# A four-layer graph network on one core: the first layer's identity term moved from VectorE and TensorE to GpSimd

### What does this kernel compute?

```python
h = maximum(ln(x), 0)                      # layer 0
A_hat = adj + eye(4096)
d = A_hat.sum(axis=1) ** -0.5
x = x + (d[:, None] * A_hat * d[None, :] @ h) @ W0.T + b0
h = maximum(ln(x), 0)                      # layer 1: agg = adj @ h, a message, a GRU cell
x = x + gru(relu((adj @ h) @ Wmsg.T + bmsg), h)
h = maximum(ln(x), 0)                      # layer 2: adj and adj.T, each scaled by its row sums
x = x + (adj / rowsum) @ h @ Win + (adj.T / colsum) @ h @ Wout
h = maximum(ln(x), 0)                      # layer 3: a*adj + (1-a)*eye, scaled by its row sums
x = x + relu(inv_deg * (a * adj + (1 - a) * eye) @ h @ W3.T + b3)
```

### What does the change do?

GpSimd adds an identity matrix to the two 128x128 diagonal blocks of each of the 16 diagonal units that the first layer multiplies, in place, after the unit's landing and ahead of ScalarE's cast. The first layer's `own`, `turn_self` and `add_own` are gone. GpSimd, which ran all its powers in one row, now walks the units as the other engines do: the parts' powers at their places, the additions two units ahead of the unit, the reciprocal deviations at theirs. The column sums (`"cols"`, taken by ScalarE with the cast) of the diagonal units are taken at a later visit of these units, in the pass of the second layer, as they must not hold the identity; the list of visits is written as data (`PASSES`) with the same order.

```diff
+def own_term(g, j, products):
+
+    return g == j and L0 in products
...
+        first = products != [L2T] and not own_term(g, j, products) and (g, j) not in seen
+        if first:
+            seen.add((g, j))
+        out.append((g, j, products, "cols" if first else ""))
...
+OWN_TERM = [u for u, load in enumerate(LOADS) if own_term(load[0], load[1], load[3])]
...
-OWN_AT, ADD_OWN_AT = {L0: -2, L1: 1, L3: -2}, (3, 1)
+OWN_AT = {L1: 1, L3: -2}
+ADD_OWN_AT = (3, 1)
...
+OWN_TERM_AHEAD = 2
...
-SELF = (L0, L1, L3)
+SELF = (L1, L3)
...
-            for n, (g, _) in enumerate(PARTS):
+            def part_scale(n):
+
+                g, _ = PARTS[n]
                 pool.wait_ge(part_ready, n + 1)
...
-            for k in range(len(NORM_OF)):
-                reciprocal_std(k)
+
+            def add_own_term(unit):
+
+                g, j, k, _, _ = LOADS[unit]
+                pool.wait_ge(landed[SLOT[unit]], 16 * landings(unit))
+                if LOADS[unit][4] == "held":
+                    pool.wait_ge(dve_folds, 2 * VU)
+                for jb in range(JB):
+                    at = jb * GC + (k * JB + jb) * P
+                    here = landed_in(unit)[:, at:at + P]
+                    last = nc.gpsimd.tensor_tensor(here, here, ident[:, :], ALU.add)
+                last.then_inc(own_term_in, 1)
+
+            pool.wait_ge(consts, 4)
+            for unit in range(UNITS + TAIL):
+                for n in range(len(PARTS)):
+                    if unit == PART_SUM[n]:
+                        part_scale(n)
+                for u in OWN_TERM:
+                    if unit == u - OWN_TERM_AHEAD:
+                        add_own_term(u)
+                for e in EPILOGUES:
+                    if e.p in NORM and unit == e.start + STATS_AT[e.p][1]:
+                        reciprocal_std(before(e, NORM))
...
                 act.wait_ge(landed[SLOT[unit]], 16 * landings(unit))
+                if unit in OWN_TERM:
+                    act.wait_ge(own_term_in, OWN_TERM.index(unit) + 1)
                 wait(act, pe_unit, s - SPLIT + 1)
...
-                if r.p in (L0, L3):
-                    dve.wait_ge(self_added, before(r.epilogue, (L0, L3)) + 1)
+                if r.p == L3:
+                    dve.wait_ge(self_added, before(r.epilogue, (L3,)) + 1)
...
-                if e.p in (L0, L3) and at == ADD_OWN_AT[e.run.has_partial]:
+                if e.p == L3 and at == ADD_OWN_AT[e.run.has_partial]:
                     add_own(e)
```

More of the change, by code:

```diff
@@ L3 @@
 from contextlib import ExitStack
+import itertools
 N = 4096
@@ L59, in sweep @@
     return out
+PASSES = [[(2, 2, [0]), (3, 3, [0]), (2, 3, [0]), (1, 1, [0]), (1, 3, [0, 1]), (1, 2, [0, 1]), (0, 3, [0, 1]), (0, 2, [0, 1]), (0, 1, [0, 1])], [(3, 2, [1]), (2, 1, [1]), (0, 0, [1]), (2, 3, [1]), (1, 1, [1]), (1, 0, [1]), (2, 2, [1]), (2, 0, [1, 2]), (3, 0, [1, 2]), (3, 3, [1]), (3, 1, [1, 2])], [(3, 0, [3]), (3, 1, [3]), (3, 2, [3]), (2, 0, [3]), (2, 1, [3]), (3, 3, [3]), (2, 2, [3]), (3, 2, [2]), (3, 3, [2]), (2, 3, [3]), (2, 1, [2]), (2, 2, [2]), (2, 3, [2, 4]), (1, 0, [3]), (1, 1, [3]), (1, 2, [3]), (1, 3, [3]), (1, 3, [2, 4]), (1, 2, [2, 4]), (1, 0, [2]), (1, 1, [2]), (0, 0, [3]), (0, 1, [3]), (0, 2, [3]), (0, 3, [3]), (0, 3, [2, 4]), (0, 2, [2, 4]), (0, 1, [2, 4]), (0, 0, [2])], [(3, 3, [4]), (3, 2, [4]), (3, 1, [4]), (1, 1, [4]), (3, 0, [4]), (1, 0, [4]), (0, 0, [4]), (2, 1, [4]), (2, 2, [4]), (2, 0, [4])]]
@@ L82, in visits @@
-    out += [(g, j, [L3], "") for g, j in ((3, 3), (3, 2), (3, 1), (1, 1), (3, 0), (1, 0), (0, 0),
-                                          (2, 1), (2, 2), (2, 0))]
+    out, seen = [], set()
+    for g, j, products in itertools.chain(*PASSES):
+        first = products != [L2T] and not own_term(g, j, products) and (g, j) not in seen
+        if first:
+            seen.add((g, j))
+        out.append((g, j, products, "cols" if first else ""))
     return out
@@ L90 @@
 UNITS = len(LOADS)
+OWN_TERM = [u for u, load in enumerate(LOADS) if own_term(load[0], load[1], load[3])]
+assert all(LOADS[u][3] == [L0] and LOADS[u][4] in ("", "held") for u in OWN_TERM)
 ALL = sorted((g, j, k) for g in range(NG) for j in range(NG) for k in range(VU))
@@ L147, in same_kind_before @@
     return sum(load[4] == LOADS[unit][4] for load in LOADS[:unit])
-PASS_ENDS = [SWEEP] + [SWEEP + VU * visits for visits in (9, 20, len(VISITS) - 10, len(VISITS))]
+PASS_ENDS = [SWEEP + VU * sum(len(p) for p in PASSES[:n]) for n in range(len(PASSES) + 1)]
 SAVED_AFTER = {(L1, 3, 2)}
@@ L180, in runs @@
         r.has_partial = r.final and len(same) > 1
+        assert len(same) <= 2
     freed = [-1, -1]
@@ L193 @@
 RUNS = runs()
-TURN_AT, PROJECT_AT = {L0: -1, L1: 1, L3: -1}, {L0: 3, L2: 2, L2T: 2, L3: 3}
-MSG_AT, GATES_AT, MIX_AT = 2, (4, 6), 11
-TAKE_AT, SCALE_AT, HIGH_AT = 2, {L2: 5, L2T: 5, L3: 6}, {L0: 7, L1: 16, L2: 12}
-ACT_NORM_AT = {L1: (16, 16), L2: (10, 11)}
-ACT_MSG_AT, ACT_GATES_AT, ACT_NEW_AT = 4, (6, 9), (7, 10)
-OWN_AT, ADD_OWN_AT = {L0: -2, L1: 1, L3: -2}, (3, 1)
-RESIDUAL_AT = {L0: 5, L1: 13, L2: 6, L2T: 6, L3: 7}
-STATS_AT, NORM_AT, LOW_AT = {L0: (5, 5), L1: (13, 14), L2: (7, 8)}, {L0: 6, L1: 15, L2: 9}, {L0: 8, L1: 17, L2: 13}
-DVE_NEW_AT, DVE_MIX_AT = (6, 9), (8, 11)
+TURN_AT = {L1: 1, L3: -1}
+PROJECT_AT = {L0: 3, L2: 2, L2T: 2, L3: 3}
+MSG_AT = 2
+GATES_AT = (4, 6)
+MIX_AT = 11
+TAKE_AT = 2
+TAKE_LATER = {}
+SCALE_AT = {L2: 5, L2T: 5, L3: 6}
+HIGH_AT = {L0: 7, L1: 16, L2: 12}
+ACT_NORM_AT = {L1: (16, 16), L2: (10, 11)}
+ACT_MSG_AT = 4
+ACT_GATES_AT = (6, 9)
+ACT_NEW_AT = (7, 10)
+OWN_AT = {L1: 1, L3: -2}
+ADD_OWN_AT = (3, 1)
+RESIDUAL_AT = {L0: 5, L1: 13, L2: 6, L2T: 6, L3: 7}
+STATS_AT = {L0: (5, 5), L1: (13, 14), L2: (7, 8)}
+NORM_AT = {L0: 6, L1: 15, L2: 9}
+LOW_AT = {L0: 8, L1: 17, L2: 13}
+DVE_NEW_AT = (6, 9)
+DVE_MIX_AT = (8, 11)
+DEGREES_AT = 22
+OWN_TERM_AHEAD = 2
 ROW_STATS_AT = (-1, 2, 0, -3)
@@ L219 @@
 BIAS_AT = [SWEEP + at for at in (26, 24, 8, 10)]
+assert all(BIAS_AT[g] > PART_SUM[LAST_PART[g]] + PART_LOW_AT[LAST_PART[g]] for g in range(NG))
 X_AFTER = (7, 1, 35, 38)
@@ L287, in take_unit @@
 def take_unit(r):
-    return (r.epilogue.start if r.final and r.p != L1 else r.closed) + TAKE_AT
+    start = r.epilogue.start if r.final and r.p != L1 else r.closed
+    return start + TAKE_AT + TAKE_LATER.get((r.p, r.g, r.final), 0)
 ACT_TAKES, DVE_TAKES = takes(False), takes(True)
@@ L429, in build_gnn @@
         fold_summed = sem("fold_summed")
+        own_term_in = sem("own_term_in")
         row_done = sem("row_done")
@@ L764, in own @@
                 layer = LAYER[e.p] % 2
[L765 to L768, removed]
+                dve.wait_ge(h_ready, NORM_OF[LAYER[e.p], e.g] + 1)
                 wait(dve, self_turned, before(e, SELF))
@@ L784, in add_own @@
                     target = y
[L785 to L790, removed]
+                nc.vector.scalar_tensor_tensor(out=target, in0=banks(2), scalar=one_m_a[:, 0:1], in1=target,
+                                               op0=ALU.mult, op1=ALU.add).then_inc(self_added, 1)
             def take(r):
@@ L995, in _ @@
                         add_bias(g)
-                if unit == SWEEP + 22:
+                if unit == SWEEP + DEGREES_AT:
                     degrees()
@@ L1054, in turn_self @@
                 wait(pe, selfT_ready, before(e, (L1,)))
-                wait(pe, self_added, before(e, (L0, L3)))
+                wait(pe, self_added, before(e, (L3,)))
                 wait(pe, z_ready, CH * before(e, (L1,)))
@@ L1069, in project @@
                 pe.wait_ge(rows_saved, NG)
-                if e.p in (L0, L3):
-                    pe.wait_ge(self_added, before(e, (L0, L3)) + 1)
+                if e.p == L3:
+                    pe.wait_ge(self_added, before(e, (L3,)) + 1)
                 source = hsT if e.p == L2 else y
```

### What did one profiled run look like?

One profiled execution on the slowest core, in us unless ns is written; L12 is line 12 of the kernel. 1 busy time (PEld: TensorE's weight loads), 2 busy tenths in 40 slices (PEclk: granted clock), 3 DMA queues, 4 the chain that ended last, 5 costly groups with the idle time before them and its releaser, 6 DMA issues.

```text
span 1132.0 us, 12069 instructions
## 1 busy us (share of the span) xinstructions
PE 1044.4 (92%) x4592; PEld 833.7 (74%) x4592; DVE 821.9 (73%) x825; ACT 682.7 (60%) x806; POOL 73.8 (7%) x46
## 2 busy tenths in 40 slices
PE   1589997989999899999999899999999999999996
PEld 1478875878787777677767688777888788887885
DVE  6577876997565878644669787857648774488996
ACT  2787578544345675645467677757537763477773
POOL 0102032010010100001010100101000100001000
PEclk9999999999999999999999999999999999999999
DMA  9999998756455777634556799868858885599984
GB/s 385 422 422 419 421 411 334 281 202 237 173 186 181 270 299 278 235 138 160 188 205 256 287 364 348 324 239 294 333 177 336 317 345 185 186 330 322 356 308 169
DMA packets 44984, 320.40 MB, mean 283 GB/s; under 512 B 5120, under 2 KB 5376, under 8 KB 6528
## 3 DMA queue, kind: packets, MB, share of 16 engines
q1 hardware_dynamic: 44928, 319.64, 75.3%
HBM read 317.53 MB, written 2.10 MB: 282 GB/s over the span
## 4 chain that ended last, share of the span: by engine, by line
PE 34%; issue 14%; DVE 7%; ACT 5%; DMA 5%; POOL 2%; POOLq 0%; DVEq 0%; ACTq 0%
PE acc L1147 19%; PE acc L1171 10%; DVE a_low L1011 4%; ACT a_high L712 4%; DMA raw<-a_rows 3%; POOL rstd L563 2%; DMA raw<-a_cols 1%; PE E L1074 1%; PE E L1097 1%; PE E L1094 1%; ACT work L590 1%; DVE stats L730 1%; PE E L1101 1%; PE E L1100 1%; DVE mv L736 0%
## 5 line engine op out<-in xcount | busy, mean ns | idle before, releaser
L1011 DVE TENSOR_TENSOR a_low<-raw,a_high 128x2048 fp32r<-128x2048 f32 x250 | 569.6, 2289 | 223.1 <-ACT a_high L712 130.0
L712 ACT CAST a_high<-raw 128x2048 fp32r<-128x2048 f32 x186 | 353.3, 1909 | 191.1 <-PE acc L1171 116.3
L1147 PE MATMUL acc<-a_high,h_high 128*128 128x512 f32 x1280 | 409.5, 401 | 41.3 <-DVE h_low L892 18.3
L1147 PE MATMUL acc<-a_high,h_low 128*128 128x512 f32 x1280 | 399.7, 394 | 0.0
L1171 PE MATMUL acc<-a_low,h_high 128*128 128x512 f32 x1280 | 340.0, 395 | 15.0 <-DVE a_low L1011 14.7
L1147 PEld LDWEIGHTS acc<-a_high,h_high 128*128 128x128 f32 x1280 | 239.1, 190 | 102.5 <-issue 41.6
L1171 PEld LDWEIGHTS acc<-a_low,h_high 128*128 128x128 f32 x1280 | 240.1, 189 | 75.7 <-DVE a_low L1011 26.1
L1147 PEld LDWEIGHTS acc<-a_high,h_low 128*128 128x128 f32 x1280 | 243.4, 190 | 52.4
L707 ACT ACTIVATE a_high<-raw 128x1024 fp32r<-128x1024 f32 x128 | 134.2, 1051 | 85.0 <-PE acc L1171 83.3
L563 POOL TENSOR_TENSOR rstd<-veps,mhalf 128x8 f32<-128x8 f32 x12 | 39.7, 3310 | 791.2 <-DVE veps L739 791.2
L590 ACT ACTIVATE work<-x,shift,rstd 128x128 f32<-128x128 f32 x64 | 26.0, 482 | 26.1 <-DVE shift L752 26.1
(11 more groups left out here) (106 smaller groups left out, 503.3 us busy)
## 6 DMA issues: line engine op xcount, KB each, us to landing
raw<-a_rows SPq DMA_DIRECT2D x186, 1024.0 KB, 5.5
raw<-a_cols SPq DMA_DIRECT2D x89, 1024.0 KB, 5.6
held<-a_rows SPq DMA_DIRECT2D x14, 1024.0 KB, 12.8
held<-a_cols SPq DMA_DIRECT2D x11, 1024.0 KB, 12.4
x<-x_in SPq DMA_DIRECT2D x4, 512.0 KB, 11.8
out<-x SPq DMA_DIRECT2D x4, 512.0 KB, 7.9
par<-params SPq DMA_DIRECT2D x1, 707.5 KB, 14.6
brow<-rows SPq DMA_DIRECT2D x2, 64.0 KB, 12.4
```

The source lines that it names most:

```text
L712: nc.scalar.copy(a_high[:, s % SPLIT, :], landed_in(unit)).then_inc(act_unit, 1)
L1011: nc.vector.tensor_tensor(a_low[:, s % SPLIT, :], new, a_high[:, s % SPLIT, :].bitcast(F32), ALU.subtract).then_inc(dve_unit, 1)
L1147: nc.tensor.matmul(acc[:, r.bank, bass.ts(c, BANK)], part[:, b, :], a_high[:, slot, column(jb, c)], start=unit == r.first and jb == 0 and ...
```

### What were the times without the change?

| | before |
|---|---|
| median of 3 runs | 1132.6 us (1132.13 to 1134.21) |
| profiled execution, own time | 1133.95 us |
| span of the profiled execution | 1132.0 us |
| PE busy | 1044.4 us (92%) |
| DVE (VectorE) busy | 821.9 us (73%) |
| ACT (ScalarE) busy | 682.7 us (60%) |
| POOL (GpSimd) busy | 73.8 us (7%) |
| DMA, the first 190 us | about 410 GB/s, 99% to 100% busy |

### What was expected?

TensorE's products were taken to bound the kernel, with the input chain at the sweep's end and VectorE deciding where the change acts. Some 5 us gained and 5 us lost cancel: 1132.5 us, range 1127 to 1138.5.

### What happened to the run time?

Slower: a run takes 0.64% more time than it did.

The changed kernel took 1139.57 us (median of 4 runs, 1138.25 to 1139.97) against 1132.37 us before (4 runs): ratio 1.0064, 95% interval 1.0041 to 1.0087. It is slower by about 7 us.

A forecast was written before the change was run, and what follows sets the result against it.

The forecast's parts named there:

- The place and the order of the loss: End of the sweep: ScalarE casts unit (3,3,1) ahead of the last head, which starts near 195, 5 us late.
- The size of the loss, 5 us: End of the sweep: the last part's head starts 5 us late and TensorE's gap of 5.44 us grows by as much.
- two pairs of additions ahead of the cast of (3,3,1): GpSimd behind the scale power, at 191.6: about 1.5 us of adds, so the cast begins at 193.1.
- The rival, 1139 us: GpSimd's adds queue behind VectorE's 2.29 us subtractions, several diagonal units come late: 1139 us; chance of slower 0.36.
- The gain, 5 us: Removed transposes and VectorE adds: 1.6 us plus about 3.4 us, together some 5 us off the path.
- The transposes of groups 1 and 0: TensorE was busy there, so removing their eight transposes each takes 0.8 us off the path twice: 1.6 us.
- VectorE's removed additions: Groups 2 and 3: three of four adds fall in VectorE's dense stretch, about 3.4 us at 1.14 us pitch.
- TensorE's wait, which was to become shorter: TensorE's 2.37 us wait before 235.88 should shorten through VectorE's removed adds; no separate size given.

### Why was the prediction wrong?

The prediction was no change, 1132.5 us in a range of 1127 to 1138.5: a loss of 5 us at the end of the sweep against a gain of 5 us from the removed work. The kernel took 1139.57 us, ratio 1.0064. **The main cause is GpSimd's additions at the eight diagonal units right behind the sweep (the first pass over the matrix):** ScalarE's casts wait for them, the normalization of the last part of the input waits behind one of these casts, and TensorE restarted 6.8 us later. With those eight left out the kernel stood at 1.0009 of the kernel before, with all sixteen units' additions left out at 0.9991. So the eight cost 6.2 us, the other eight 2.0 us, and what the change removes is worth 1 us, each good to 1 to 3 us. Loss and gain were both mis-sized, in the same direction.

- *The place and the order of the loss: right.* It was said that the last part's head (its normalization on ScalarE) would start 5 us late, as it stands behind the cast of unit (3,3,1), the second 1 MB piece of the last diagonal block, whose addition GpSimd makes only after the part's powers. The head went from 190.04 to 196.88 us, TensorE's restart from 195.67 to 202.51. With the head moved one unit earlier on ScalarE, ahead of that cast, the restart came at 198.34 us.
- *The size of the loss, 5 us: too small.* The restart moved by 6.84 us. The sum began at the old start of GpSimd's power, 185.29 us; that power began at 187.97 us. The prediction named the addition to unit (3,3,0) ahead of it, but gave it no time: that pair of additions took 2.69 us, to 187.87. It also left out that the first units' additions delay casts and subtractions and thereby the power's input, which came at 187.90 us. In the other direction, it put 1.5 us for two pairs of additions ahead of the cast of (3,3,1); no run shows that term, as the cast came behind one pair, 0.9 us after the powers. And it left out the units (1,1) altogether, where an addition took 2.35 us and a cast waited 4.27 us for GpSimd.
- *The rival, 1139 us: its number came about, but its mechanism is a part only.* It let additions queue behind VectorE's subtractions. They do: up to 2.55 us instead of 0.45. But GpSimd writes of 0.95 us in their place, which the subtractions did not lengthen, still left the kernel at 1.0048. In the traces the stretch from the sweep's end to the restart was 19.5 us without additions, 22.2 with a signal of 0.1 us per unit in their place, 24.0 with the writes and 25.8 with the additions: 2.7 us for order, 1.8 for GpSimd's time, 1.8 for the hold. By time the same steps (0.9991, 1.0001, 1.0048, 1.0064) are 1.1, 5.3 and 1.8 us, each good to 2 to 3 us. How the 8 us divide among the three stays open.
- *The gain, 5 us: the step that failed most.* It came out at 1 us. The transposes of groups 1 and 0 gave 0.9 us each in most traces, as said. VectorE's removed additions were put at 3.4 us. In the trace without any addition VectorE reached the variance of group 3, the first group to finish, 2.0 us sooner behind the restart than before (29.3 against 31.3 us), so a part of that came; but 0.5 us was lost again at once, and TensorE's wait, which was to become shorter, grew from 2.37 to 3.99 us, while the one ahead of it shrank from 1.21 to 0.51. VectorE's removed addition for group 2 had run just while GpSimd computed the power of group 3's variance; in its place came a subtraction that held the power up, 3.64 us instead of 1.64, and the normalization waited for it: it began 3.9 us behind the variance instead of 3.4. With one VectorE copy from PSUM put back there, the power took 1.64 us, the normalization began after 3.4 us and the wait was 2.37 us. What that is worth in time the medians do not settle (0.9979 with the copy, 0.9991 without, intervals overlapping), so where the rest of the missing 4 us went stays open.
- *The clock: left out of the sum, but not what made the gap dearer.* From 196 to 205 us the granted clock was 0.69 before, with TensorE busy all 9.00 us, and 0.51 after, the 1.2 GHz level, with TensorE busy for 2.49 us; from 205 to 225 us it was 1.00 and 0.96, with TensorE busy for 19.63 and 20.00 us. TensorE had stood idle for 5.44 and 11.08 us. So in both kernels the gap was followed by products at half rate, at a cost of some 2.8 us before and 2.0 us after (estimates: busy time times the missing share of the clock). Later the clock was 0.79 before and 0.82 after from 232 to 240 us, and 1.00 and 0.80 from 240 to 250 us, where the changed kernel had a second wait, of 2.49 us.

### What carries over to other kernels?

A cheap step moved to an idle engine is not free when it stands between a landing and the first use: price the engine's whole program order there, above all what it must finish first, and what stands behind the waiting step on the next engine. Try the position of the step's neighbours as well as the step, since here moving one ScalarE step by one unit took back 4.2 of the 6.8 us by which the restart was late (in the kernel's time 2.6 us, with overlapping intervals). And before counting the removal of work as gain, look at which instruction moves up into its place and what that one disturbs.

### What did the runs show of the hardware?

A GpSimd addition of 128x128 takes 0.45 us alone and up to 2.55 us when VectorE subtracts two SBUF operands at the same time. A power of 128x8 took 3.64 us when such a subtraction had begun just ahead of it (225.52 and 225.67 us), and 1.64 us when a VectorE copy from PSUM had (224.86 and 225.03 us); there a subtraction that began at 226.00 us, while the power ran, took its usual 2.28 us and did not lengthen the power. A GpSimd write of 128x1024 takes 0.95 us either way. The Trainium skill, page "SBUF — State Buffer", section "Who interferes with whom", says that a VectorE instruction with two SBUF inputs contends with a GpSimd instruction that reads SBUF and not with one that only writes it; the traces agree for the additions, for the power behind a subtraction and for the writes. And 1.22 us more work on VectorE in a dense stretch cost the kernel nothing that the times show (0.9979 against 0.9991).
